# Cross-attention, self-attention and expert block on one core: first loads by quarter, queries a chunk earlier, second biases in one pass

## The chip, the core and the metric

One core of one Trainium2 chip runs one program. The metric is device microseconds per execution, lower is better. Before the change three timed runs took 554.31 to 556.1 us, with a median of 554.97.

## What is computed

Two batches of 128 latent rows `x` (width 512) pass three blocks, each with a residual. The reference, cut to its shape (LN is a layer norm without weights):

```python
# x: (2,128,512)   ctx: (2,2048,512)
x = x + xattn(LN(x), ctx, mask)      # 16 heads of 32; keys, values from 2048 context rows
x = x + attn(LN(x))                  # 16 heads, causal, 128 rows
h = LN(x)
p = softmax(h @ gate_w.T); comb = p kept for its two largest of 8, else 0
y = sum_e comb[e] * ((silu(h@w1[e]+b1[e]) * (h@w3[e]+b3[e])) @ w2[e] + b2[e])
y = y + the same for one shared expert (weight 1)
x = x + y
```

All data is float32. Precise products are made on TensorE from split parts: a value is cast to float32r (`_hi`), the remainder is kept as a second float32r part (`_lo`), and a product is the sum of hi*hi, hi*lo and lo*hi.

## The kernel before

The engines run five written-out programs (`@block.sync` for SP, `gpsimd` for POOL, `tensor` for PE, `scalar` for ACT, `vector` for DVE) tied by semaphores; nothing is scheduled by a planner. Within each engine the order is that of the text.

**Cross-attention** runs in four stages: two batches times two halves of 8 heads. The context comes in chunks of 256 rows, eight per stage (`NCH`), with three slots (`CS`). In a stage, `order(s)` (lines 287 to 314) lists the steps; all engines walk the same list and do their own part of each step. ("K", n) projects the keys of chunk n (24 products with 256 columns), ("V", n) its values, ("S", u) makes the scores of unit u (one head, half of the 2048 keys), ("E", u) their exp, ("A", g) transposes four 128x128 pieces of probabilities, ("O", g) multiplies them by the values. Unit u+2 uses the scores bank of unit u, so the scores of u+2 wait for the exp of u (line 681). DVE takes the maximum of the scores (line 1265), ACT makes the exp (line 1063). The pieces that A makes lie in three banks `TP`; ACT copies out the even ones (line 1049), DVE the odd ones (line 1311), and A of step g waits for the copy of step g-3 (line 706). ("W", n) and ("C", n) are the next stage's weight and chunk splits on POOL.

**The first stage** has extra steps: ("x", 0) transposes the normalised latents, ("q", n) projects two of the four column blocks of the queries (lines 615 to 623, 16 plain float32 products), ("split_q", n) splits them on ACT and DVE. SP then stores them to DRAM (`store_queries`, called in the step ("K", 1), line 430) and ACT loads them again in the layout that the scores need (`load_queries`, in the step ("load_q", 0)). A chunk of keys is stacked into `kst` for the scores by 12 transfers of SP for every two chunks (`stack_keys`). ACT issues the chunk loads (`load_c`) and the weight loads (`load_w`, in ("K", 1)) between its other work.

**First loads.** SP issues mask, chunk 0, the latents, chunk 1, the biases, the query weights, chunk 2; ACT issues the key and the value weights of stage 0 (lines 390 to 402 and 992 to 996). TensorE multiplies the identity by itself `WARM` times meanwhile. The first chunk and the first key weights are split by quarter (`first_quarter`, line 1214): ACT casts the chunk's quarter, DVE casts the weights' quarter and makes both remainders; K0's first half consumes them quarter by quarter. POOL makes the mask row (`mask_row`) and the remainders of chunks 1 to 3.

**After the last stage** come the output projection, the self-attention, the third norm and the experts. An expert is four `up` steps (48 products of 256 columns each) and a `down` step (24 products of 512 columns); in expert e its third up step is preceded by the `down` of expert e-1. The gate's weights `comb` are made by DVE in 15 steps (lines 1473 to 1488) while the first expert's up products run. TensorE transposes them (line 911) after the third up step of the first expert, and in the second expert `second_biases` (line 914) multiplies them by the nine rows of second biases `b2s` in plain float32. DVE adds each expert's output to `x1` (line 1501) and SP stores `x1` by batch (line 462). SP loads the experts' weights `eraw` once the last scores are done (line 450).

## Time and profile before

| what | us |
|---|---|
| median of three timed runs | 554.97 (554.31 to 556.1) |
| the profiled execution | 556.07 |
| its span, first to last instruction | 554.3 |
| TensorE busy in it | 538.2 |
| DVE, ACT, POOL busy in it | 355.3, 264.7, 86.4 |

The profile is of one execution. Its times are microseconds from the start of the span. A label like L582 is a line of the kernel before; TensorE products made by a helper all carry the helper's line (L582 `products`, L588 `plain`), so they are told apart by their tiles. TensorE's weight loads (PEld) run beside its products. Products are pipelined, so a product's record is longer than the distance to the next. Transfers are listed at the queue that issues them (SPq, ACTq).

### The profile page before, as it was taken

The page shows a single profiled execution, that of the slowest core. Times are in us where ns is not written, and L with a number is a line of the kernel's source. Part 1 is how long each engine was busy: PE and PEld are TensorE (multiplying, and loading weights), DVE is VectorE, ACT ScalarE, POOL GpSimd, SP SyncE. Part 2 cuts the span into 40 slices and gives each one's busy share as a digit, 9 for nine tenths or more (in the row PEclk, how much of TensorE's full clock was granted, in tenths as well). Part 3 has the DMA queues.
Part 4 walks back from the last instruction along what each step waited for, and adds up shares of the span by engine and source line. Part 5 has one row for each costly group of instructions (what it writes and reads, how often), then busy time and mean ns, then how long its engine had stood idle before and what let it go on. Part 6 is the DMA issues. An engine that isn't in the chain of part 4 may idle for free.

```text
span 554.3 us, 11726 instructions
## 1 busy us (share of the span) xinstructions
PE 538.2 (97%) x4790; PEld 489.6 (88%) x4790; DVE 355.3 (64%) x529; ACT 264.7 (48%) x463; POOL 86.4 (16%) x91
## 2 busy tenths in 40 slices
PE   7999899999999999999999999999999999999997
PEld 6999888999988999989999986785889999999996
DVE  7545677456775547674557685467757666676643
ACT  3214577123576134774224783664644555545521
POOL 4400571000742000822000002122000000000000
PEclk7999999999999999999999999999999999999999
DMA  8688933287922497722396794030434554655201
GB/s 305 183 239 234 241 88 106 77 214 202 233 79 73 113 243 183 185 77 70 88 218 143 213 383 199 11 144 1 153 133 171 189 193 151 227 161 218 76 1 38
DMA packets 34633, 86.64 MB, mean 156 GB/s; under 512 B 5373, under 2 KB 12541, under 8 KB 30344
## 3 DMA queue, kind: packets, MB, share of 16 engines
q1 hardware_dynamic: 25322, 66.18, 40.5%
q10 hardware_dynamic: 9264, 19.79, 11.5%
q8 instruction: 34, 0.56, 0.4%
q14 instruction: 13, 0.11, 0.1%
HBM read 59.20 MB, written 1.59 MB: 110 GB/s over the span
## 4 chain that ended last, share of the span: by engine, by line
PE 80%; DVE 8%; issue 5%; ACT 3%; DMA 3%; ACTq 1%; SPq 0%; DVEq 0%
PE TP L582 30%; PE O L582 12%; PE S L582 9%; PE TP L714 7%; PE O L729 5%; PE S L688 4%; PE TP L588 3%; PE S L588 3%; DVE nmx L1265 2%; ACT c_hi L1017 1%; PE S L865 1%; PE O L588 1%; DVE pt L1311 1%; DVE c_lo L1226 1%; DMA craw<-ctxT 1%
## 5 line engine op out<-in xcount | busy, mean ns | idle before, releaser
L1063 ACT ACTIVATE prob<-S,nmx 128x1024 f32<-128x1024 f32 x64 | 71.5, 1118 | 48.8 <-DVE nmx L1265 48.8
L1265 DVE TENSOR_REDUCE nmx<-S 128x1 f32<-128x1024 f32 x64 | 78.0, 1218 | 16.2 <-PE S L688 16.2
L582 PE MATMUL TP<-c_hi,w_hi 128*128 128x256 f32 x256 | 75.9, 297 | 4.9 <-DVE c_lo L1220 2.5
L582 PE MATMUL TP<-c_hi,w_lo 128*128 128x256 f32 x256 | 73.4, 287 | 0.0
L582 PE MATMUL TP<-c_lo,w_hi 128*128 128x256 f32 x256 | 73.4, 287 | 0.0
L714 PE MATMUL TP<-ident,prob 128*128 128x128 f32 x512 | 64.8, 275 | 2.6 <-DVE pt L1311 1.9
L714 PEld LDWEIGHTS TP<-ident,prob 128*128 128x128 f32 x512 | 57.2, 140 | 10.4 <-issue 4.3
L1377 DVE TENSOR_TENSOR e_lo<-eraw,e_hi 128x2048 fp32r<-128x2048 f32 x27 | 61.7, 2285 | 3.3 <-ACT e_hi L1115 3.2
L582 PE MATMUL TP<-x_hi,e_hi 128*128 128x256 f32 x208 | 58.7, 282 | 0.0
L582 PE MATMUL TP<-x_lo,e_hi 128*128 128x256 f32 x208 | 58.6, 282 | 0.0
L582 PE MATMUL TP<-x_hi,e_lo 128*128 128x256 f32 x208 | 58.5, 281 | 0.0
L582 PEld LDWEIGHTS TP<-c_hi,w_hi 128*128 128x128 f32 x256 | 49.8, 195 | 9.0 <-DVE c_lo L1226 4.4
L1226 DVE TENSOR_TENSOR c_lo<-craw,c_hi 128x1024 fp32r<-128x1024 f32 x19 | 23.3, 1225 | 51.9 <-ACT c_hi L1017 51.9
L1311 DVE COPY pt<-TP 128x512 f32<-128x512 f32 x64 | 43.1, 686 | 17.6 <-PE TP L714 17.6
L1115 ACT CAST e_hi<-eraw 128x2048 fp32r<-128x2048 f32 x27 | 51.2, 1906 | 5.2 <-PE S L582 5.0
L582 PEld LDWEIGHTS TP<-c_lo,w_hi 128*128 128x128 f32 x256 | 50.1, 196 | 0.4
L582 PEld LDWEIGHTS TP<-c_hi,w_lo 128*128 128x128 f32 x256 | 50.0, 195 | 0.0
L1049 ACT COPY pt<-TP 128x512 f32<-128x512 f32 x64 | 37.2, 587 | 17.4 <-PE TP L714 17.1
L688 PE MATMUL S<-kst,qst 97*128 97x512 f32 x128 | 43.5, 421 | 0.5 <-ACT prob L1063 0.5
L1292 DVE TENSOR_SCALAR pt<-TP,bias_x 128x256 fp32r<-128x256 f32 x64 | 27.9, 478 | 19.7 <-PE TP L582 19.6
L582 PEld LDWEIGHTS TP<-x_lo,e_hi 128*128 128x128 f32 x208 | 39.5, 190 | 0.4
L582 PEld LDWEIGHTS TP<-x_hi,e_hi 128*128 128x128 f32 x208 | 39.4, 190 | 0.3
(191 smaller groups left out, 1210.2 us busy)
## 6 DMA issues: line engine op xcount, KB each, us to landing
eraw<-w SPq DMA_DIRECT2D x27, 1024.0 KB, 4.7
kst<-pt SPq DMA_DIRECT2D x192, 128.0 KB, 3.6
craw<-ctxT ACTq DMA_DIRECT2D x29, 512.0 KB, 4.4
wraw<-xwT ACTq DMA_DIRECT2D x8, 512.0 KB, 5.5
craw<-ctxT SPq DMA_DIRECT2D x3, 512.0 KB, 8.3
qst<-q_parts SPq DMA_DIRECT2D x18, 64.0 KB, 2.3
prob<-xwT SPq DMA_DIRECT2D x1, 1024.0 KB, 9.0
q_parts<-prob SPq DMA_DIRECT2D x2, 512.0 KB, 4.4
```

What stands on the lines that cost most here:

```text
L582: mm = nc.tensor.matmul(out_ap, l, r, start=(ic == 0 and n == 0), stop=(ic == IC - 1 and n == 2))
L588: mm = nc.tensor.matmul(out_ap, a(ic), b(ic), start=(ic == 0), stop=(ic == IC - 1))
L688: mm = nc.tensor.matmul(S[:, 2 * (u % 2) + n, :], qst[0:KROWS, h // HPC, h % HPC, :], kst[0:KROWS, h // HPC, h % HPC, keys], start=True, s ...
L714: mm = nc.tensor.transpose(TP[:, g % TB, (2 * k + hl) * P:(2 * k + hl + 1) * P], home(2 * p + hl)[:, keys], ident[:, :])
L1049: nc.scalar.copy(pt_of(g), TP[:, g % TB, :]).then_inc(pt_out[0], 1)
L1063: nc.scalar.activation(home(h), S[:, 2 * (u % 2):2 * (u % 2) + 2, :].rearrange("p n k -> p (n k)"), ACT.Exp, bias=nmx[one], accum_out=den[ ...
L1115: nc.scalar.copy(e_hi(slot)[:, k], eraw[:, k]).then_inc(e_hi_made, 1)
L1226: nc.vector.tensor_tensor(c_lo[:, n], craw[:, n], f32(c_hi[:, n]), ALU.subtract).then_inc(c_made[c], 1)
L1265: nc.vector.tensor_reduce(nmx[:, h // HPC, half, h % HPC:h % HPC + 1], S[:, 2 * (u % 2):2 * (u % 2) + 2, :].rearrange("p n k -> p (n k)"), ...
L1292: i = nc.vector.tensor_scalar(part[0][:, o].bitcast(F32R), TP[:, n % 2, o * CK:(o + 1) * CK], bias_x[:, 1, oc:oc + 1], None, ALU.add)
L1311: nc.vector.tensor_copy(pt_of(g), TP[:, g % TB, :]).then_inc(pt_out[1], 1)
L1377: nc.vector.tensor_tensor(e_lo(slot)[:, k], eraw[:, k], f32(e_hi(slot)[:, k]), ALU.subtract).then_inc(e_made, 1)
```

## The change

- **First loads.** SP issues chunk 0 as four quarters and then the value weights; ACT issues only the key weights, as two halves. ACT casts the quarters of both; DVE makes only the two remainders. One of the two square roots of the first norm on ACT comes ahead of the cast of chunk 1. POOL's mask row waits for the first weight split. `WARM` is 8 instead of 11.
- **Order of the first stage.** The second query step and both query splits come ahead of K2 instead of behind it; SP stores the queries in the step ("q", 1). The scores begin behind K5 instead of ahead of it, so that S5 comes behind V6, directly ahead of A0. The other stages keep their order. The weights of stage 1 are loaded in K5 instead of K1.
- **Second biases.** The nine bias rows are loaded three times into rows 0, 32 and 64 of a cleared tile; POOL makes float32r parts of them (hi, hi, lo) and of `comb` (hi, lo, hi). TensorE transposes the parts (96 columns) after the fourth up step of the first expert, and one float32r product per batch with 96 rows gives the biases. SP waits for POOL's memset before these loads.
- **End.** The last expert's output for the second batch is made, added and stored in two column halves, in two banks (`down_parts`).

```diff
@@ -75,12 +75,14 @@
 KROWS = 3 * HD + 1
-WARM = 11
+WARM = 8
 WARM_ROWS = (5, 3)
...
 GATE_STEPS = 3 + 6 * B
+
+KG = 3 * HD
 FC = 4
@@ -182,7 +184,9 @@
         ebs = sb("ebs", [P, 2, NE, FC], F32, late)
-        b2s = sb("b2s", [NE, D], F32, late)
+        b2s = sb("b2s", [KG, D], F32, late)
+        b2p = sb("b2p", [KG, D], F32R, late)
+        combp = sb("combp", [P, B, KG], F32R, late)
         causal = sb("causal", [P, T], F32, late)
...
@@ -249,6 +253,9 @@
+        first_craw_in = [sem(f"first_craw_in_{ic}") for ic in range(IC - 1)] + [craw_in[0]]
+        first_wraw_in = [sem("first_wraw_in"), wraw_in[0]]
+
         s_mm, nmx_made, exp_done = sem("s_mm"), sem("nmx_made"), sem("exp_done")
...
@@ -289,15 +297,22 @@
-                out = [("K", 0), ("V", 0), ("x", 0), ("K", 1), ("q", 0), ("K", 2), ("q", 1), ("split_q", 0), ("split_q", 1),
+                out = [("K", 0), ("V", 0), ("x", 0), ("K", 1), ("q", 0), ("split_q", 0), ("q", 1), ("split_q", 1), ("K", 2),
                        ("V", 1), ("load_q", 0)]
...
                        ("V", 1), ("fold", s - 1)]
-            out += [("K", 3), ("V", 2), ("K", 4), ("V", 3), ("S", 0), ("E", 0), ("K", 5), ("S", 1), ("E", 1),
-                    ("V", 4), ("S", 2), ("E", 2), ("K", 6), ("S", 3), ("E", 3), ("K", 7), ("S", 4), ("E", 4), ("W", 0),
-                    ("V", 5), ("C", 0), ("S", 5), ("E", 5), ("V", 6), ("C", 1), ("A", 0), ("A", 1), ("S", 6),
+            if s == 0:
+
+                out += [("K", 3), ("V", 2), ("K", 4), ("V", 3), ("K", 5), ("S", 0), ("E", 0), ("V", 4), ("S", 1), ("E", 1),
+                        ("K", 6), ("S", 2), ("E", 2), ("K", 7), ("S", 3), ("E", 3), ("W", 0), ("V", 5), ("C", 0), ("S", 4), ("E", 4),
+                        ("V", 6), ("C", 1), ("S", 5), ("E", 5)]
+            else:
+                out += [("K", 3), ("V", 2), ("K", 4), ("V", 3), ("S", 0), ("E", 0), ("K", 5), ("S", 1), ("E", 1),
+                        ("V", 4), ("S", 2), ("E", 2), ("K", 6), ("S", 3), ("E", 3), ("K", 7), ("S", 4), ("E", 4), ("W", 0),
+                        ("V", 5), ("C", 0), ("S", 5), ("E", 5), ("V", 6), ("C", 1)]
+            out += [("A", 0), ("A", 1), ("S", 6),
                     ("A", 2), ("A", 3), ("E", 6), ("S", 7), ("E", 7), ("V", 7), ("W", 1), ("C", 2), ("S", 8)]
@@ -378,6 +393,12 @@
+        def down_parts(e, slot, b):
+
+            if isinstance(e, int) and e == NE - 1 and b == B - 1:
+                return [(2 * slot + b + 2 * n, slice(n * D // 2, (n + 1) * D // 2)) for n in range(2)]
+            return [(2 * slot + b, slice(0, D))]
+
         def up_bank(f):
@@ -389,7 +410,9 @@
                 sp.dma_start(mask_u, mask).then_inc(mask_in, 16)
-                sp.dma_start(craw[:, 0], ctxT[0, 0]).then_inc(craw_in[0], 16)
+                for ic in range(IC):
+                    sp.dma_start(craw[:, 0, ic], ctxT[0, 0][:, ic]).then_inc(first_craw_in[ic], 16)
+                sp.dma_start(wraw[:, 1], xwT[2][:, :, 0:HW]).then_inc(wraw_in[1], 16)
                 sp.dma_start(x_a, x.rearrange("b t d -> t b d")).then_inc(x_in, 16)
@@ -426,8 +449,8 @@
                         stack_keys(s, n)
-                        if s == 0 and n == 1:
-                            store_queries()
+                    elif what == "q" and n == 1:
+                        store_queries()
@@ -446,7 +469,9 @@
             sp.dma_start(ebs[:, :, :, :], eb).then_inc(ffn_small_in, 16)
-            sp.dma_start(b2s[:, :], eb2).then_inc(ffn_small_in, 16)
+            sp.wait_ge(parts_zero, 1)
+            for part in range(3):
+                sp.dma_start(b2s[part * HD:part * HD + NE, :], eb2).then_inc(b2_in, 16)
             sp.wait_ge(s_mm, STAGES * UNITS)
@@ -458,9 +483,10 @@
             for b in range(B):
-                sp.wait_ge(acc_step, B * NE + b + 1)
-                sp.dma_start(out[b], x1[:, b, :]).then_inc(out_stored, 16)
-            sp.wait_ge(out_stored, 16 * B)
+                for n, (_bank, cols) in enumerate(down_parts(NE - 1, 0, b)):
+                    sp.wait_ge(acc_step, B * NE + b + n + 1)
+                    sp.dma_start(out[b][:, cols], x1[:, b, cols]).then_inc(out_stored, 16)
+            sp.wait_ge(out_stored, 16 * (B + 1))
@@ -488,7 +514,9 @@
             def mask_row():
+
                 pool.wait_ge(mask_made, 1)
+                pool.wait_ge(w_made, 1)
                 nc.gpsimd.tensor_scalar(mask_nan[:, 0:1], mask_nan[:, 0:1], -3.0e38, 10.0, ALU.mult, ALU.mult).then_inc(mask_made, 1)
@@ -556,6 +584,7 @@
             pool.wait_ge(v_mm, STAGES * NCH)
+            nc.gpsimd.memset(b2s[:, :], 0.0).then_inc(parts_zero, 1)
             nc.gpsimd.memset(causal[:, :], 0.0).then_inc(consts, 1)
@@ -569,6 +598,22 @@
                                         ALU.mult).then_inc(ss_normed, 1)
+
+
+            pool.wait_ge(b2_in, 48)
+            nc.gpsimd.tensor_copy(b2p[:, :], b2s[:, :]).then_inc(b2_split, 1)
+            pool.wait_ge(b2_split, 1)
+            third = slice(2 * HD, KG)
+            nc.gpsimd.tensor_tensor(b2p[third, :], b2s[third, :], f32(b2p[third, :]), ALU.subtract).then_inc(b2_split, 1)
+
+            pool.wait_ge(b2_split, 2)
+            nc.gpsimd.memset(f32(combp[:, :, :]), 0.0).then_inc(parts_zero, 1)
+            pool.wait_ge(parts_zero, 2)
+            pool.wait_ge(gate_step, GATE_STEPS)
+            for part in (0, 2):
+                nc.gpsimd.tensor_copy(combp[:, :, part * HD:part * HD + NE], comb[:, :, :]).then_inc(comb_split, 1)
+            pool.wait_ge(comb_split, 2)
+            nc.gpsimd.tensor_tensor(combp[:, :, HD:HD + NE], comb[:, :, :], f32(combp[:, :, 0:NE]), ALU.subtract).then_inc(comb_split, 1)
...
@@ -906,15 +951,16 @@
-                pe.wait_ge(gate_step, GATE_STEPS)
+                pe.wait_ge(comb_split, 3)
                 for b in range(B):
-                    mm = nc.tensor.transpose(S[0:NE, 0, b * T:(b + 1) * T], comb[:, b, :], ident[:, :])
+                    mm = nc.tensor.transpose(S[0:KG, 0, b * T:(b + 1) * T], f32(combp[:, b, :]), ident[:, :])
                 mm.then_inc(combT_mm, 1)
...
                 pe.wait_ge(combT_out, 1)
+                pe.wait_ge(b2_split, 2)
                 for b in range(B):
-                    mm = nc.tensor.matmul(S[:, B + b, :], combT[:, b * T:(b + 1) * T], b2s[:, :], start=True, stop=True)
+                    mm = nc.tensor.matmul(S[:, B + b, :], combT[:, b * T:(b + 1) * T], b2p[:, :], start=True, stop=True)
                 mm.then_inc(b2_mm, 1)
@@ -964,11 +1010,12 @@
                 for b in range(B):
-                    mm = products(S[:, 2 * slot + b, :],
-                                  lambda ic: (g_hi[:, slot, ic, b * T:(b + 1) * T], g_lo[:, slot, ic, b * T:(b + 1) * T]),
-                                  lambda ic: (e_hi(slot)[:, 2, ic, :], e_lo(slot)[:, 2, ic, :]),
-                                  *([inner_ready] if b == 0 else []))
-                    mm.then_inc(y_mm, 1)
+                    for bank, cols in down_parts(e, slot, b):
+                        mm = products(S[:, bank, cols],
+                                      lambda ic: (g_hi[:, slot, ic, b * T:(b + 1) * T], g_lo[:, slot, ic, b * T:(b + 1) * T]),
+                                      lambda ic: (e_hi(slot)[:, 2, ic, cols], e_lo(slot)[:, 2, ic, cols]),
+                                      *([inner_ready] if b == 0 else []))
+                        mm.then_inc(y_mm, 1)
@@ -979,7 +1026,7 @@
                         gate()
-                    if f == 2 and first_one:
+                    if f == 3 and first_one:
                         weights_transposed()
@@ -989,6 +1036,11 @@
         def _(act):
+            def load_first_keys():
+                for half in range(2):
+                    parts = slice(2 * half, 2 * half + 2)
+                    act.dma_start(wraw[:, 0, parts], xwT[1][:, parts, 0:HW]).then_inc(first_wraw_in[half], 16)
+
             def load_w(s):
@@ -1017,17 +1069,20 @@
             def first():
-                load_w(0)
+                load_first_keys()
...
                 nc.scalar.activation(std[:, 0:1], epsc[:, 0:1], ACT.Sqrt)
-                act.wait_ge(craw_in[0], 16)
                 for ic in range(IC):
+                    act.wait_ge(first_craw_in[ic], 16)
                     nc.scalar.copy(c_hi[:, 0, ic], craw[:, 0, ic]).then_inc(first_c, 1)
+                    if ic % 2 == 0:
+                        act.wait_ge(first_wraw_in[ic // 2], 16)
+                    nc.scalar.copy(w_hi[:, 0, ic], wraw[:, 0, ic]).then_inc(first_w, 1)
                 split_w()
+                ln_sqrt(0, 0)
                 split_c(0, 1)
-                for b in range(B):
-                    ln_sqrt(0, b)
+                ln_sqrt(0, 1)
                 split_c(0, 2)
@@ -1072,7 +1127,8 @@
                             load_c(s + 1, n + CS - NCH)
-                        if n == 1 and not last:
+
+                        if n == (5 if s == 0 else 1) and not last:
                             load_w(s + 1)
...
@@ -1212,13 +1268,12 @@
             def first_quarter(ic):
-                nc.vector.tensor_copy(w_hi[:, 0, ic], wraw[:, 0, ic]).then_inc(first_w, 1)
+                dve.wait_ge(first_c, ic + 1)
+                nc.vector.tensor_tensor(c_lo[:, 0, ic], craw[:, 0, ic], f32(c_hi[:, 0, ic]), ALU.subtract).then_inc(
+                    first_rest if ic < IC - 1 else c_made[0], 1)
                 dve.wait_ge(first_w, ic + 1)
...
                     first_rest if ic < IC - 1 else w_made, 1)
-                dve.wait_ge(first_c, ic + 1)
-                nc.vector.tensor_tensor(c_lo[:, 0, ic], craw[:, 0, ic], f32(c_hi[:, 0, ic]), ALU.subtract).then_inc(
-                    first_rest if ic < IC - 1 else c_made[0], 1)
...
@@ -1496,16 +1549,17 @@
                 for b in range(B):
-                    dve.wait_ge(y_mm, B * e + b + 1)
                     dve.wait_ge(acc_step, B * (e + 1))
-                    nc.vector.scalar_tensor_tensor(x1[:, b, :], S[:, 2 * slot + b, :], comb[:, b, bass.ds(e, 1)],
-                                                   x1[:, b, :], ALU.mult, ALU.add).then_inc(acc_step, 1)
+                    for n, (bank, cols) in enumerate(down_parts(e, slot, b)):
+                        dve.wait_ge(y_mm, B * e + b + n + 1)
+                        nc.vector.scalar_tensor_tensor(x1[:, b, cols], S[:, bank, cols], comb[:, b, bass.ds(e, 1)],
+                                                       x1[:, b, cols], ALU.mult, ALU.add).then_inc(acc_step, 1)
...
                         dve.wait_ge(combT_mm, 1)
-                        nc.vector.tensor_copy(combT[:, :], S[0:NE, 0, 0:TOK]).then_inc(combT_out, 1)
+                        nc.vector.tensor_copy(combT[:, :], S[0:KG, 0, 0:TOK]).then_inc(combT_out, 1)
                     dve.wait_ge(silu_made, FC * e + f + 1)
```

## Rows read from the trace of the kernel before

**Rows 1.** The page, busy time, share of the span, instructions of each engine.
```profile
PE 538.2 (97%) x4790; PEld 489.6 (88%) x4790; DVE 355.3 (64%) x529; ACT 264.7 (48%) x463; POOL 86.4 (16%) x91
```

**Rows 2.** TensorE's waits: who waited for whom, us in total, times, longest us.
```profile
PE TP L582 <- DVE c_lo L1220: 2.5, 1, 2.5
PE TP L582 <- DVE c_lo L1226: 2.3, 4, 1.4
```

**Rows 3.** Windows, one expert: us, busy by engine (instructions), granted clock, DMA share, GB/s.
```profile
450.00:467.00 17.00, 17.00 (x121) 15.93 (x120) 11.38 (x13) 8.78 (x11) 0.00 (x0) 1.00 0.54 189
```

**Rows 4.** Timeline of the start: start us, us, engine, operation [idle before <-releaser].
```profile
1.57 4.21 PE L767 MATMUL S<-ident 128*128 128x128 f32 x22 [1.57 <-POOL ident L536]
...
5.85 1.32 ACT L1026 CAST c_hi<-craw 128x256 fp32r<-128x256 f32 x4 [2.25 <-DMA craw<-ctxT]
...
12.26 2.45 POOL L470 TENSOR_TENSOR c_lo<-craw,c_hi 128x1024 fp32r<-128x1024 f32 x1 [5.02 <-ACT c_hi L1017]
```

**Rows 5.** The chain that ended last, in order of time: start us, us, what.
```profile
6.38 1.02 DVE w_hi L1215
...
8.24 3.01 PE TP L582 x9
...
11.33 6.52 PE TP L582 x39
17.85 0.87 PE S L611 x8
18.72 2.87 PE TP L582 x24
21.59 3.46 PE S L588 x16
...
34.08 4.97 DMA q_parts<-prob
...
42.67 5.71 DMA craw<-ctxT
...
413.03 1.91 PE S L917 x4
...
545.33 5.70 PE S L582 x24
```

**Rows 6.** Windows of the start, columns as in rows 3.
```profile
1.30:4.70 3.40, 3.13 (x14) 3.13 (x15) 2.91 (x2) 1.49 (x2) 1.92 (x11) 1.00 0.65 236
4.70:8.10 3.40, 1.09 (x10) 0.89 (x8) 1.68 (x3) 1.32 (x4) 2.28 (x3) 1.00 1.06 379
...
11.50:14.90 3.40, 3.40 (x17) 3.40 (x18) 2.97 (x5) 0.97 (x2) 2.45 (x1) 0.50 0.55 222
```

**Rows 7.** Timeline of TensorE in stage 0, ahead of S2 and K7.
```profile
53.14 0.74 PE L688 MATMUL S<-kst,qst 97*128 97x512 f32 x2 [0.50 <-ACT prob L1063]
...
58.64 0.39 PE L582 MATMUL TP<-c_hi,w_hi 128*128 128x256 f32 x1 [1.44 <-DVE c_lo L1226]
```

**Rows 8.** Transfers into kst: timeline of SP, and landing in a quiet stretch.
```profile
22.53 8.63 SPq L412 DMA_DIRECT2D kst<-pt  x12
...
kst<-pt SPq DMA_DIRECT2D x2, 128.0 KB, 2.5
```

**Rows 9.** Timelines of ACT and DVE around the first transposes of stage 0.
```profile
65.41 1.11 ACT L1063 ACTIVATE prob<-S,nmx 128x1024 f32<-128x1024 f32 x1 [1.62 <-DVE nmx L1265]
...
68.97 0.59 ACT L1049 COPY pt<-TP 128x512 f32<-128x512 f32 x1
...
69.97 1.22 DVE L1265 TENSOR_REDUCE nmx<-S 128x1 f32<-128x1024 f32 x1
```

**Rows 10.** Timeline at the transposes of the gate's weights.
```profile
404.12 0.10 PEld L911 LDWEIGHTS S<-ident,comb 128*9 128x9 f32 x2 [0.34 <-DVE comb L1487]
```

**Rows 11.** Timeline of the end, DVE's last sum.
```profile
551.06 0.75 DVE L1501 SCALAR_TENSOR_TENSOR x<-S,comb,x 128x512 f32<-128x512 f32 x1 [2.00 <-PE S L582]
```

**Rows 12.** Timelines of POOL and ACT behind the last stage.
```profile
336.27 0.20 POOL L559 MEMSET causal<- 128x128 f32 x1
...
354.65 1.88 ACT L1115 CAST e_hi<-eraw 128x2048 fp32r<-128x2048 f32 x1
```

More of the change, by code:

```diff
@@ L200, in perceiver_kernel @@
         comb = sb("comb", [P, B, NE], F32, late)
-        combT = sb("combT", [NE, TOK], F32, late)
+        combT = sb("combT", [KG, TOK], F32R, late)
         self_ = ExitStack()
@@ L272, in perceiver_kernel @@
             sem(n) for n in ("gate_mm", "gate_step", "gate_exp", "combT_mm", "combT_out", "b2_mm", "acc_step"))
+        b2_in, parts_zero, b2_split, comb_split = (sem(n) for n in ("b2_in", "parts_zero", "b2_split", "comb_split"))
         eraw_in = [sem(f"eraw_in_{n}") for n in ("w1", "w3", "w2")]
@@ L900, in gate @@
             def gate():
-                pe.wait_ge(ffn_small_in, 48)
+                pe.wait_ge(ffn_small_in, 32)
                 pe.wait_ge(xT_out, 3 * B)
@@ L1174, in expert @@
                     act.wait_ge(h_mm, FC * e + f + 1)
-                    act.wait_ge(ffn_small_in, 48)
+                    act.wait_ge(ffn_small_in, 32)
                     nc.scalar.activation(silu[:, f % 2, :], up_bank(f)[:, 0:TOK], ACT.Silu,
@@ L1231, in first @@
                 nc.vector.tensor_reduce(mask_nan[:, 0:1], mask_u, AX.X, ALU.min).then_inc(mask_made, 1)
-                dve.wait_ge(wraw_in[0], 16)
-                dve.wait_ge(craw_in[0], 16)
                 for ic in range(IC):
```

## The prediction

> **What bounds the kernel now.** I read the page's busy line first, then TensorE's waits, the windows, the chain of waits, and the timelines of the stretches that the change touches. TensorE is busy 538.2 of 554.3 us, the engines that feed it much less [rows 1]: what the change is worth is TensorE work removed and TensorE holes closed. The holes named in the waits are few: 2.5 us before the first products (to the first c_lo), and four waits for c_lo later, the longest 1.4 [rows 2]. In the expert part a 17 us window is 17.00 us busy [rows 3]: work taken off TensorE there is time saved.
>
> The profiled execution took 556.07 us, its span 554.3, so 1.77 lie around it. The three timed runs have a median of 554.97, 1.1 below the profiled one. I take the gain from the span and subtract it from the median.
>
> **The start.** Before, the first chunk (512 KB) is on hand at 5.85, where ACT's first c_hi cast begins [rows 4], the key weights (512 KB) at 6.38, where DVE's first w_hi begins [rows 5]. DVE does three operations per quarter (w_hi, w_lo, c_lo), and TensorE follows it: nine products, three quarters, take 3.01 from 8.24, 1.00 per quarter [rows 5]. The first half of K0 ends at 11.33, K0 and V0 at 17.85, 8 transposes (0.87) follow, K1 starts at 18.72, by its first record some 0.2 earlier [rows 5]. From 5.78, where the warm-up products end [rows 4], to 8.24 TensorE has nothing to do. Its granted clock is 1.00 in the window before 8.1 and 0.50 in the one that ends at 14.9, the 2.4 and the 1.2 GHz levels; 17 records in 3.40 us there are 0.20 to 0.21 per product [rows 6], K1's 24 in 2.87 are 0.12, the upper level again [rows 5].
>
> After, the two queues begin with just the megabyte that K0 needs. 236 GB/s over 1.3 to 4.7 are 0.80 MB, 379 GB/s follow [rows 6], so the half megabyte of weight half 0 and two chunk quarters has moved at about 4.0, all of it at 5.4. Before, the same megabyte was seen 0.5 to 1.0 later than that. So quarter 0 stands at 4.8, half 1 of the weights at 6.4. ACT now makes both casts; four quarter casts took 1.32 [rows 4], 0.31 to 0.40 each. DVE keeps two of its three operations, 0.35 each. Quarter 0: cast to 5.2, w_lo to 5.6, products at 5.65. Quarter 1: 6.35. Quarter 2 waits for half 1: 6.4 + 0.4 + 0.4, 7.25. Quarter 3: 8.0. First half of K0 done at 8.65 instead of 11.33: 2.7 earlier.
>
> Then 12 products of K0 and 24 of V0 follow. WARM falls from 11 to 8: 22 records took 4.21 [rows 4], so 16 take 3.1 and end near 4.7, and the hole is about 1 us instead of 2.46. What the clock does after it is the term that the trace doesn't show. If it falls at 8.1 and is back by about 11.5, 13 products go at 0.21 and 23 at 0.12, V0 ends at 14.2. If it stays up: 13.0. If it stays low to 14.9 as before: 15.8. What is late next is a floor: the second chunk is still the third half megabyte or later on its queue; its c_hi on ACT (1.32 at most, the four quarter casts together) now stands behind the value weights' split and the first square root, near 11 to 12.1, and its c_lo on POOL takes 2.45 [rows 4], so K1 can't start before 14.7. The mask row, which moves behind the first w_lo on POOL, runs from about 8 to 10.6, before that c_lo, and delays only the mask's way through DRAM, whose reader (the first scores) is 30 us off. With 0.87 for transposes K1 starts at 15.2 against 18.5. **Gain 3.3**, from 1.5 (quarters half a microsecond late, clock low to 14.9) to 3.8 (floor).
>
> Quarters are a risk by the Trainium skill, DMA: Bandwidth & Descriptors, Rules for kernel authors, which wants many small transfers made into one large one. The trace doesn't bear out a fixed price that adds up: twelve 128 KB transfers into kst are issued in 8.63 us, while one of them takes 2.5 to land in a quiet stretch [rows 8].
>
> **Queries, and the scores put off.** Before, stage 0 has two holes: 0.67 before S2 at 53.14 (its label says 0.50, since the drain of the last product is counted) and 1.6 before K7 at 58.64 [rows 7], 2.26 together. K7's is the end of a line: ACT waits for q_parts (4.97), issues six query loads to 42.67, the chunk load queued behind them takes 5.71 [rows 5], and c_hi, c_lo and the next chunk's follow late. After, q1 stands before K2: it is done at 15.2 + 2.87 + 2 x 3.46 [rows 5] = 25.0, its split 2.4 later; SP, whose twelve issues for the K1 stack (8.63) now begin near 18.5, is free at 27.1 to 27.8. The store lands near 32.7, ACT's six loads are out at 36.3, chunk 6 is on hand at 42.0, just when V3 ends and releases its slot. So neither the first scores nor K6 waits. For K7 I count from the start of K5: K5 2.87, S0 0.47, V4 2.87, S1 0.47, K6 2.87, S2 0.47: K7 is reached at 10.0. DVE's key copies end at 4.85, the maximum (1.22) at 6.0, the exp (1.11) at 7.1 [rows 9], v copy and c_hi at 8.6, c_lo at 9.85. It just fits; I give it 0 to 0.6.
>
> New is the end of V6: S5 now stands right before A0. A3 reuses the buffer that ACT copies out for A0, and that copy is behind E5 on ACT: maximum 1.22, exp 1.11, copy 0.59 with their gaps, 3.5 us after S5 starts [rows 9]. TensorE reaches A3 after S5, A0, A1, S6, A2: 0.47 + 0.79 + 0.54 + 0.43 = 2.2. **A new wait of 1.27**, hidden only as far as something else is late. Net gain 2.26 - 1.27 = **1.0**, from 0.2 to 2.2. Moving load_w(1) to K5 takes a megabyte off the crowded early queue; POOL reads it after V5, some 10 us later. Cost nothing.
>
> **Second biases.** The plain float32 products take 1.91; 24 products of 512 columns take 5.70, 0.23 each [rows 5], so two split products take 0.46, plus up to 0.4 of restart. **Gain 1.3** (1.0 to 1.45). The transposes moved behind the fourth up product no longer wait for the last gate step, a hole of 0.34 [rows 10]: **0.3**. POOL's three small operations, of the size of a 0.20 memset [rows 12], need about 0.3 each with their waits from 404.1, so the parts stand at 405.1 and TensorE asks at 406.7.
>
> The added wait on SP (for POOL's memset) holds the b2 loads and the expert loads queued behind them. POOL comes to it after the factors, where causal's memset stands at 336.27, so the expert loads go out near 338.3. Their first reader is ACT's cast at 354.65 [rows 12], 16 us later; three megabytes at 379 GB/s [rows 6] need 8 and a landing. Cost nothing; uncovered it would cost at most the 8 us by which these loads move. POOL's split of b2 runs near 381, where DVE copies out of PSUM, and I charge nothing.
>
> **The end.** The last block in halves: 24 products of 0.12 instead of 12 of 0.23, +0.15; the last DVE sum of 0.75 [rows 11] becomes about 0.4; the store behind it stays. **0.2** (0 to 0.4).
>
> **Sum:** 3.3 + 1.0 + 1.3 + 0.3 + 0.2 = 6.1; 554.97 - 6.1 = 548.9 us (span 548.2).
>
> **Rivals.** (1) *The start gives half*: the clock stays low as long as before, quarters come late: 1.5 + 1.0 + 1.3 + 0.3 + 0.2 = 4.3, so 550.7. For it: the clock was low for some 6.7 us after a hole; against it: a hole less than half as long. The Trainium skill, TensorE: Matmul & The Clock Gate, What's actually happening, says that the number of slow matmuls at a start varies between runs of one kernel; one profile can't show that. (2) *Everything closes*: clock up, no wait at A3: 3.8 + 2.2 + 1.45 + 0.3 + 0.3 = 8.0, 546.9. (3) *Quarters land one behind the other*, each paying 2.5 us [rows 8]: the last at 1.2 + 10 = 11.2, first half of K0 at 12.6, K1 0.3 later than now: 6.1 - 3.6 = 2.5, 552.5. [...] (4) *The exps never catch up*, slower than before: stage 0 enters the transposes one exp later, and each of the nine scores S7 to S15 waits 0.8 for the exp two before it, 7.2 in all: 6.1 - 7.2 = -1.1, 556.1, and 557.9 with the weak start. It decides if the waits go on behind V7; against it, V7 gives ACT and DVE 2.87 us to work off 1.2.
>
> **How the numbers follow.** Forecast 0.57, (1) 0.22, (2) 0.13, (3) 0.04, (4) 0.04. The forecast's own bounds are about 547.5 to 550; with (1) and (2) in it the range is 546.2 to 551.6. 0.3%, about what a measurement of this kernel tells from no change, is 1.7 us: 553.3 to 556.6. Half of (4) falls within it, and with the tail of (3) I say same 0.05, slower 0.02, faster 0.93.
>
> **What would show it.** First products near 5.7, the first half of K0 done at 8.7, K1 near 15.2, second biases of half a microsecond, no c_lo wait before K7, a wait of about 1.3 for ACT's pt copy at the fourth transposes of stage 0, expert windows as full as before. It is wrong if K1 starts after 17, if K6 or K7 still waits for c_lo, or if scores wait again and again in stage 0.

## The result, and the profile after

Median of 13 runs on one chip: 551.06 us, the kernel before 554.94 there; ratio 0.9942, 95% interval 0.9924 to 0.996. The forecast was 548.9: the direction is right and the gain too small, 3.9 us by the medians instead of 6.1. By the median the time lies just inside the range, whose end is 551.6; by the ratio, which weighs every run, it is 0.9942 of 554.97, or 551.75, just outside, and the gain is 3.2. The profiled execution took 550.59, its span is 548.8.

The page of the kernel after, busy line [rows 1], and TensorE's longest waits [rows 2] (us in total, times, longest):

```profile
PE 533.7 (97%) x4794; PEld 487.2 (89%) x4794; DVE 354.4 (65%) x526; ACT 266.0 (48%) x467; POOL 89.9 (16%) x98
```
```profile
PE TP L759 <- ACT pt L1104: 2.0, 5, 1.3
...
PE S L656 <- DVE prob L1258: 1.4, 1, 1.4
PE TP L627 <- DVE w_lo L1275: 1.4, 2, 1.2
PE TP L627 <- DVE c_lo L1281: 0.9, 3, 0.3
```

The c_lo waits of 2.5 and 1.4 are gone. In their place stand three, of which the forecast had the last: for quarter 1 (w_lo L1275, 1.2), for the norm of the latents (prob L1258, 1.4), and for ACT's pt copy (1.3). The same three in the timeline of the kernel after, with what makes them (start us, us, engine, operation [idle before <-releaser]) [rows 4, 5, 7]:

```profile
5.62 0.58 PE L627 MATMUL TP<-c_hi,w_hi 128*128 128x256 f32 x1 [0.27 <-DVE w_lo L1275]
7.79 0.39 PE L627 MATMUL TP<-c_hi,w_hi 128*128 128x256 f32 x1 [1.17 <-DVE w_lo L1275]
16.09 0.66 PE L656 MATMUL S<-ident,prob 128*128 128x128 f32 x4 [1.44 <-DVE prob L1258]
16.50 0.37 PE L627 MATMUL TP<-c_hi,w_hi 128*128 128x256 f32 x1
...
67.06 0.66 PE L759 MATMUL TP<-ident,prob 128*128 128x128 f32 x4 [1.25 <-ACT pt L1104]
...
409.59 0.69 PE L963 MATMUL S<-b2p,combT 96*128 96x512 f32 x2
...
4.37 0.41 ACT L1078 CAST c_hi<-craw 128x256 fp32r<-128x256 f32 x1 [1.13 <-DMA craw<-ctxT]
6.54 0.40 ACT L1078 CAST c_hi<-craw 128x256 fp32r<-128x256 f32 x1 [1.47 <-DMA craw<-ctxT]
...
9.80 1.23 DVE L1268 TENSOR_TENSOR w_lo<-wraw,w_hi 128x1024 fp32r<-128x1024 f32 x1 [0.71 <-ACT w_hi L1062]
12.40 0.74 DVE L1258 TENSOR_SCALAR prob<-prob,mv,rstd 128x512 f32<-128x512 f32 x1
14.52 1.51 DVE L1258 TENSOR_SCALAR prob<-prob,mv,rstd 128x512 f32<-128x512 f32 x1
546.16 0.48 DVE L1555 SCALAR_TENSOR_TENSOR x<-S,comb,x 128x256 f32<-128x256 f32 x1 [0.81 <-PE S L627]
...
9.91 2.95 POOL L524 TENSOR_SCALAR pt<-aT,mask_nan 2x2048 fp32r<-2x2048 uint8 x1 [0.17 <-POOL mask_nan L522]
13.39 2.36 POOL L496 TENSOR_TENSOR c_lo<-craw,c_hi 128x1024 fp32r<-128x1024 f32 x1 [0.52 <-ACT c_hi L1069]
```

The first product stands at 5.62 (forecast 5.65), but quarter 1 lands 2 us after quarter 0, so the second waits until 7.79. K1 starts at 16.50 instead of 18.48 [rows 5]. Windows of the start, kernel after (us, busy by engine, granted clock, DMA share, GB/s) [rows 6]:

```profile
1.30:4.70 3.40, 3.13 (x14) 3.13 (x15) 2.91 (x2) 1.82 (x4) 1.88 (x10) 1.00 0.70 220
4.70:8.10 3.40, 1.97 (x9) 1.38 (x8) 1.88 (x6) 1.93 (x8) 0.00 (x0) 1.00 1.02 336
...
11.50:14.90 3.40, 3.15 (x27) 2.91 (x25) 2.54 (x8) 1.65 (x3) 2.88 (x2) 1.00 0.74 300
```

The clock stays at its upper level. The transfers move 220 and 336 GB/s where before had 236 and 379; over all profiles of the study the first of these windows shows no difference (220 to 238 in nine with quarters, 212 to 241 in five with one transfer), the second a small one (334 to 365 against 364 to 379).

### The profile page after: what moved, and what is told of

The parts are those of the page before. It is cut to its first block, busy times and chain, and to the rows that moved or that the text cites. A ratio compares the mean times of both kernels' runs of the same rounds, so it can differ in the third digit from the quotient of the medians.

```text
span 548.8 us, 11744 instructions
## 1 busy us (share of the span) xinstructions
PE 533.7 (97%) x4794; PEld 487.2 (89%) x4794; DVE 354.4 (65%) x526; ACT 266.0 (48%) x467; POOL 89.9 (16%) x98
## 3 DMA queue, kind: packets, MB, share of 16 engines
q10 hardware_dynamic: 8752, 19.27, 11.5%
## 4 chain that ended last, share of the span: by engine, by line
PE 82%; DVE 7%; issue 4%; ACT 3%; DMA 2%; SPq 2%; DVEq 0%; ACTq 0%
PE TP L627 32%; PE O L627 12%; PE S L627 9%; PE TP L759 7%; PE O L774 5%; PE S L733 3%; PE TP L633 3%; PE S L633 3%; DVE nmx L1318 2%; PE S L910 1%; PE O L633 1%; SPq L435 1%; DVE pt L1364 1%; ACT c_hi L1069 1%; DMA kst<-pt 1%
## 5 line engine op out<-in xcount | busy, mean ns | idle before, releaser
L627 PE MATMUL TP<-c_hi,w_hi 128*128 128x256 f32 x256 | 74.7, 292 | 2.4 <-DVE w_lo L1275 1.4
L627 PEld LDWEIGHTS TP<-c_hi,w_hi 128*128 128x128 f32 x256 | 48.9, 191 | 6.1 <-DVE c_lo L1281 2.6
L627 PEld LDWEIGHTS TP<-x_hi,e_lo 128*128 128x128 f32 x208 | 39.7, 191 | 0.0
```

What stands on the lines that cost most here:

```text
L627: mm = nc.tensor.matmul(out_ap, l, r, start=(ic == 0 and n == 0), stop=(ic == IC - 1 and n == 2))
```

## The experiments

Twelve kernels in three groups, each on one chip beside the kernel before: after_again, old_start, start_only and a3fix (before: 555.21); tail_only, order_only, old_order and mask_mid (555.0); after_third, w1_back, w5_only and one_load_mid (555.11). Ratios are to those runs. One reading goes through all of them, so it stands here: from TensorE's timelines, the start of K1's first product, the start of the eight ident transposes that end stage 0 (L737 before), and the difference, the length of the stage.

| kernel | ratio [95%] | K1 | stage 0 ends | length |
|---|---|---|---|---|
| before | 1 | 18.48 | 105.18 | 86.70 |
| tail_only | 0.9957 [0.9944, 0.9969] | 18.28 | 103.83 | 85.55 |
| order_only | 1.0011 [0.9999, 1.0023] | 19.22 | 104.79 | 85.57 |
| old_start (order + tail) | 0.9955 [0.9941, 0.9968] | 18.66 | 106.53 | 87.87 |
| start_only | 1.0019 [1.0, 1.0039] | 15.83 | 106.00 | 90.17 |
| old_order (start + tail) | 0.9982 [0.997, 0.9993] | 15.55 | 105.27 | 89.72 |
| w5_only | 0.9984 [0.9965, 1.0004] | 15.36 | 106.43 | 91.07 |
| w1_back | 1.002 [1.0008, 1.0032] | 17.68 | 109.14 | 91.46 |
| after | 0.9942 [0.9924, 0.996] | 16.50 | 102.20 | 85.70 |
| after_again | 0.9909 [0.9896, 0.9923] | 17.43 | 103.13 | 85.70 |
| after_third | 0.9946 [0.9927, 0.9965] | 16.27 | 102.04 | 85.77 |
| a3fix | 0.9905 [0.989, 0.992] | 17.42 | 103.31 | 85.89 |
| mask_mid | 0.9944 [0.9922, 0.9965] | 15.82 | 101.47 | 85.65 |
| one_load_mid | 0.9915 [0.9902, 0.9927] | 15.64 | 101.42 | 85.78 |

Two cautions for reading it. The kernel after gave 0.9909 in one group and 0.9942 and 0.9946 in others, with intervals that don't meet; so times are compared within a group where possible. And a profile is one execution, sometimes a long one: those of after_again, old_start, a3fix and w1_back took 2.9, 2.05, 1.9 and 1.5 more than their medians. Pairs that share all of stage 0 differ by 1.15 (before, tail_only), 2.3 (order_only, old_start) and 0.45 (start_only, old_order), so a length that differs by 2.3 or less from another shows nothing by itself.

**The kernel again (after_again, after_third).** No edit.

> The changed kernel once more, to see how far its executions spread and what a second profile shows. Theory A (the start is worth little in most executions, because the kernel before usually starts at the upper clock and then waits for the norm of the latents): 551 us in the median, first K1 product near 16.5 as in the first profile. Theory B (the first loads land at very different times from one execution to the next, and the slow executions lose up to 4 us there): again a spread of some 4 to 5 us, and a second profile with another time for the second quarter. Theory C (the spread is born later, in the query store and the chunk loads of stage 0): K1 at the same time in both profiles, and another wait ahead of K5 to K7.

550.02. Its profiled execution, of 552.91, was the slowest of its five, and shows two differences from the one above. DVE and POOL, timeline of after_again:

```profile
9.24 2.88 DVE L1268 TENSOR_TENSOR w_lo<-wraw,w_hi 128x1024 fp32r<-128x1024 f32 x1 [0.98 <-ACT w_hi L1062]
13.51 0.55 DVE L1258 TENSOR_SCALAR prob<-prob,mv,rstd 128x512 f32<-128x512 f32 x1
15.43 1.53 DVE L1258 TENSOR_SCALAR prob<-prob,mv,rstd 128x512 f32<-128x512 f32 x1
...
9.09 1.96 POOL L524 TENSOR_SCALAR pt<-aT,mask_nan 2x2048 fp32r<-2x2048 uint8 x1 [0.17 <-POOL mask_nan L522]
```

Here the mask row begins 0.15 ahead of w_lo, takes 1.96, and w_lo ends 1.07 after it: one waited for nearly the whole of the other. In the profile above w_lo begins 0.11 ahead, takes 1.23, and the mask row waits, 2.95. The Trainium skill, SBUF — State Buffer, Who interferes with whom, says that a DVE instruction with two SBUF inputs contends with a POOL instruction that reads SBUF, that such contention is an exclusive lock, and that issue order decides who blocks. Both profiles agree with it: from the first's start to the second's end it is 3.06 and 3.03, where one behind the other, 1.23 and 1.96, would be 3.19.

What the lock costs shows when the landing of the loads is taken out. From the start of ACT's cast of the second quarter (L1078 in the kernel after) to K1 it is 9.7 to 10.2 where w_lo came first or the mask row stood elsewhere (after, after_third, start_only, old_order, w5_only, mask_mid), and 11.7 in all three where the mask row came first (after_again, a3fix, w1_back). So the lost race costs 1.7. In after_again the quarter came 0.8 earlier than in the profile above (cast at 5.72 instead of 6.54), and K1 stands only 0.93 later. after_third was expected to show one of the two cases, and did: w_lo 1.22, mask row 2.92, K1 at 16.27, stage 85.77, and a median of 551.07.

The other 1.4 us of after_again lie behind stage 0. Its scores waited for the key stack (waits of after_again, 75 to 345 us; the profile above has none there), and 0.6 less went to c_lo than above, so that 1.2 of the 1.4 are seen:

```profile
PE S L733 <- DMA kst<-pt: 1.8, 2, 1.0
```

**The start alone, and all but the start.**

```
start_only: before + quarter loads, splits by quarter, WARM = 8, mask row
            behind the first split of weights; order, store and tail of before
old_start:  after with WARM = 11, craw[:, 0] in one transfer, load_w(0),
            splits and mask row as before
```

> The kernel before with the new start alone. Theory A: 554, 1 us below before. The forecast's term: 551.7. Theory B: a spread of 4 to 5 us as in the changed kernel, with a median near 554. Theory C: no more spread than before.

> The changed kernel with the start of the kernel before (loads, casts, mask row, warm-up); order, second biases and end stay changed. Theory A: about 1 us above the changed kernel, so 552, with K1 near 17.6 when the clock stays up. The forecast's own term (3.3 for the start): 554. Theory B: the spread of the changed kernel is gone, all executions within 2 us. Theory C: the spread stays.

The start alone gained nothing, 556.97. K1 starts 2.65 earlier than before, and the stage is 3.5 longer. Chain of waits of start_only:

```profile
31.46 8.45 DMA q_parts<-prob
43.22 5.97 DMA craw<-ctxT
```

The store of the queries takes 8.45, 4.97 before [rows 5], and ends at 39.91 where it ended at 39.05. Without the start the kernel took 552.86: in the whole, the start is worth the difference to the kernel after, 0.5% or 2.6 us in the same group, 0.1% or 0.5 to 0.7 us by the ratios of the other two. The profile of old_start is a long one: its wait at A3 is 2.05, and the granted clock behind it 0.61 in the 3.4 us from 69.3, which no other profile of this order shows at that place.

**The wait at A3 taken out (a3fix).**

```
-  ("V", 6), ("C", 1), ("S", 5), ("E", 5)] + [("A", 0), ("A", 1), ("S", 6), ("A", 2), ("A", 3), ...
+  ("V", 6), ("C", 1)] + [("A", 0), ("A", 1), ("S", 5), ("E", 5), ("A", 2), ("S", 6), ("A", 3), ...
```

> The changed kernel with S5 and E5 put behind A1 in the first stage, so that ACT copies out A0 ahead of the fifth exp. If the wait of 1.25 us at the fourth transposes comes from that order, as forecast, it is gone and the time is 1.2 us below the changed kernel. Rival: TensorE then waits for the fifth exp at S7 instead and the time is the same.

550.24, the same as after_again on that chip. The wait of 1.25 went, and this one came, as the rival had it (timeline of a3fix):

```profile
68.54 0.73 PE L734 MATMUL S<-kst,qst 97*128 97x512 f32 x2 [1.34 <-ACT prob L1119]
```

The exp is late by that much either way; the order only decides who waits for it. This profile also shows what the clock is worth in the start, which is that of the kernel after: it lost the race above, TensorE stood 1.83 for w_lo, and the granted clock fell (windows and timeline of a3fix):

```profile
11.50:14.90 3.40, 2.74 (x17) 2.74 (x18) 2.88 (x7) 1.25 (x3) 0.62 (x1) 0.77 0.65 270
14.90:18.30 3.40, 3.40 (x24) 3.40 (x24) 3.02 (x6) 1.93 (x3) 3.40 (x2) 0.73 0.50 176
...
15.41 1.53 DVE L1259 TENSOR_SCALAR prob<-prob,mv,rstd 128x512 f32<-128x512 f32 x1
17.42 0.37 PE L628 MATMUL TP<-c_hi,w_hi 128*128 128x256 f32 x1
```

K1 starts at 17.42, as in after_again (17.43), where the same race was lost and the clock stayed at 1.00. In all nine profiles of the start with quarters K1 begins 0.46 to 0.48 behind the end of the second norm row (here 15.41 + 1.53), whether the clock was low (a3fix, w1_back) or not.

**The other parts alone.**

```
tail_only:  before + split second biases, combination weights by parts, last stores in halves
order_only: before + order(0), store_queries() at ("q", 1), load_w(s + 1) at n == 5
old_order:  after with the order(0), store and load_w of before
```

> The change's second biases, combination weights and last stores alone; start and first stage are those of the kernel before. By the forecast's terms 1.3 + 0.3 + 0.2 = 1.8 us under the kernel before, 553.4 where that takes 555.2. Read from the two profiles instead, the lead of the changed kernel grew by 0.5 to the fourth up product, by 1.15 to the first down product and by 0.84 from there to the end, together 2.5: 552.7. Rival: the part products add a wait of their own that the early stages' lead hides, and the tail alone is worth under 0.8: above 554.4.

> The kernel before with the first stage's new order, with the query store moved and with the next weights' load at the sixth chunk; old start, old tail. The forecast's term: 1.0 under the kernel before, 554.2 where that takes 555.2 (two holes of 2.26 closed, one of 1.27 opened). Rival: the run with the old start, which holds order and tail together, gained only 2.3 and showed a wait of 2.0 ahead of the transposes instead of 1.27; if the tail alone is worth 2.5, the order alone is worth nothing, 555 to 555.5.

> The changed kernel with the first stage's order, query store and weight load of the kernel before: new start and new tail. If the parts add up: start alone was 1.8 slower than before, the tail gives 1.8 to 2.5, so about 554.5 to 555.2. If the new start is only spoiled by where the old order stores the queries, the same wait for qst of some 1.7 us and the same longer waits for chunk splits (c_lo, 2 us and more) are seen as in the run of the start alone. Rival (the start is worth 2 us whatever the order): 551 to 551.5, with no wait for qst.

The tail alone gives 2.4 (0.43% of 555.0), more than the forecast's 1.8. The order alone gives nothing, or costs 0.6. Start and tail together give 1.0, less than the tail alone: in the old order the new start costs 1.4. The waits of tail_only, 35 to 75 us, say what there was for the order to close:

```profile
PE TP L615 <- DVE c_lo L1261: 1.2, 1, 1.2
```

This stage is that of the kernel before, but here only 1.2 is lost in it, where the forecast read 2.26 [rows 7]; order_only has no such wait, and one of 1.3 at A3 instead.

**The load of the next weights.**

```
w1_back (from after):      -  if n == (5 if s == 0 else 1) and not last:
                           +  if n == 1 and not last:
w5_only (from old_order):  -  if n == 1 and not last:
                           +  if n == (5 if s == 0 else 1) and not last:
```

> The changed kernel, only the next stage's weights loaded again at K1 instead of the sixth chunk. Theory: with the new start the first stage is held by the transfers that run from 16 to 46 us (their share of the DMA engines 0.9 to 1.1 in the old order), and moving 1 MB out of that stretch is what lets the new start through. Then the first stage takes 87.5 to 89 instead of 85.7 from K1's first product, waits for c_lo of 2 to 3 us come back, and the time is 552.5 to 553.5. Rival: it is the order of products (queries ahead, scores put off) that does it, and the time stays at 550 to 551.5.

> New start and new tail, the first stage's order of before, only the next stage's weights loaded at the sixth chunk. Without that move this kernel took 553.8 and waited 3.0 for c_lo, 1.2 for qst and 0.4 for prob in the first stage, which took 89.7 from K1's first product. Theory (transfers): the waits for c_lo fall to 1.2 to 1.6 as in the run of the tail alone and that for qst shrinks under 1; the stage takes 86 to 87.5; 551 to 552. Rival (the order decides): still 553.5 to 554, with the wait for qst unchanged.

The largest single effect of the study: with this one line put back the kernel takes 556.62, 5.5 us more than after_third by the medians and 4.1 by the ratios, and is slower than before. Chain of waits, TensorE's timeline and windows of w1_back:

```profile
30.89 10.52 DMA q_parts<-prob
46.00 0.95 ACT c_hi L1069
46.97 1.24 DVE c_lo L1280
48.25 5.49 PE TP L627 x24
```
```profile
48.25 0.58 PE L627 MATMUL TP<-c_hi,w_hi 128*128 128x256 f32 x1 [3.28 <-DVE c_lo L1280]
```
```profile
45.50:48.90 3.40, 0.65 (x3) 0.65 (x4) 1.93 (x3) 1.93 (x3) 0.00 (x0) 0.71 1.11 239
48.90:52.30 3.40, 3.40 (x18) 3.40 (x18) 1.83 (x4) 1.92 (x2) 0.00 (x0) 0.50 1.00 330
52.30:55.70 3.40, 3.40 (x23) 3.32 (x23) 2.24 (x6) 0.41 (x1) 0.00 (x0) 0.78 0.21 82
```

The megabyte of weights, issued ahead of the store, moves with it: the store takes 10.52 and ends at 41.41. ACT waits for it in order, issues its six query loads behind it, and only then makes the casts of a chunk queued behind them, at 46.0. TensorE stands for 3.28, and its granted clock falls to 0.50, the 1.2 GHz level, and is up again only after 52.3: the 24 products at 48.25 take 5.49, where such 24 take 2.87 at the upper level [rows 5]. Hole and clock together come to 5.9, about the 5.8 by which the stage is longer in this profile.

What the load does to the store is seen across the kernels. ACT issues the load at 20.1 to 20.7 in the four with the old order and the load at K1, whenever K1 begins; the store goes out as the queries are done (timelines of before, then start_only, ACT and SP):

```profile
20.27 1.23 ACTq L996 DMA_DIRECT2D wraw<-xwT  x2
33.70 0.82 SPq L418 DMA_DIRECT2D q_parts<-prob  x2
...
20.09 1.53 ACTq L1007 DMA_DIRECT2D wraw<-xwT  x2
31.06 0.92 SPq L423 DMA_DIRECT2D q_parts<-prob  x2
```

The store takes 4.97 in before and 4.46 in tail_only, where it goes out late, but 8.45, 8.31 and 10.52 in start_only, old_order and w1_back, which issue it at 30.2 to 31.1. With only the load moved (w5_only against old_order) it takes 3.56.

But the load's place is not enough: w5_only, with the load moved and the products in the old order, took 554.23, no better than old_order (553.84). Its c_lo wait fell from 3.0 to 1.4 and the wait for qst went, as the theory of the transfers says, and another came (timeline of w5_only, and its chain of waits):

```profile
69.73 0.65 PE L752 MATMUL TP<-ident,prob 128*128 128x128 f32 x4 [3.56 <-ACT pt L1097]
```
```profile
57.71 11.28 DMA kst<-pt
```

The last stack of keys takes 11.28. Over 45 to 75 us a transfer of a stack lands in 7.4 in the median, 3.6 in old_order, whose load runs earlier. ACT's copies into pt wait for the stack, so the A steps wait for ACT. In the kernel after, where K5 to K7 stand earlier against the scores, the stack of the chain takes 5.75 from 65.90 and the wait at A3 is 1.25; that the order of the products makes this difference is read from these rows, not tested by itself. So here the rival was right too: beside the new start, load and order are needed together, neither gives the gain alone. The load moved alone under the old start, and the new order with the old start and the load at K1, were not run.

**The start's own floor.**

```
mask_mid (from after):     -  mask_row() ahead of rest_c(0, 1), with pool.wait_ge(w_made, 1)
                           +  mask_row() between rest_c(0, 1) and rest_c(0, 2), without it
one_load_mid (from that):  -  for ic in range(IC): sp.dma_start(craw[:, 0, ic], ctxT[0, 0][:, ic])
                           +  sp.dma_start(craw[:, 0], ctxT[0, 0])
```

> The changed kernel with POOL's mask row behind the rest of chunk 1 instead of behind the first split of weights. If POOL and DVE hold each other up in the start (the split w_lo of the value weights took 2.88 in one profile of the changed kernel, where the mask row began 0.15 us before it, and 1.23 in the other, where it began 0.11 earlier and the mask row took 2.95 instead of 1.96), w_lo takes 1.23 here, V's first products don't wait for it, K1's first product stands at 16.5 or a little before, and the executions scatter less, about 549.7 to 550. The second norm row still takes 1.5 beside POOL's rest of chunk 1. Rival: the scatter comes from the stacking of keys (scores that wait for kst by 1 to 2 us); then it stays at 549.7 to 553.

> As the run with POOL's mask row behind the rest of chunk 1, but chunk 0 by one transfer instead of four quarters; the rest of the new start stays. Theory: the quarters' short rows cost transfer rate and land chunk 1 and the latents later, so that one transfer puts the first product later (6.2 to 6.6 instead of 5.5) and yet K1's first product no later than the 15.82 of that run, since K1 waits for the latents' norm and chunk 1; time as there, 550 to 551. Rival: the quarters' earlier start carries through, and K1 stands 0.5 to 1 later, 551 to 552.

mask_mid: w_lo takes its 1.2, K1 starts at 15.82, the earliest so far, and the median of 550.82 is not told apart from the kernel after; two of its six runs took 553.4 and 553.9, so the lock isn't all that scatters them. one_load_mid: the first product comes 1.1 later than in mask_mid, and K1 0.18 earlier. Timeline and windows of one_load_mid:

```profile
6.62 0.39 PE L625 MATMUL TP<-c_hi,w_hi 128*128 128x256 f32 x1 [1.31 <-DVE w_lo L1273]
15.64 0.37 PE L625 MATMUL TP<-c_hi,w_hi 128*128 128x256 f32 x1
...
5.36 0.40 ACT L1076 CAST c_hi<-craw 128x256 fp32r<-128x256 f32 x1 [2.13 <-DMA craw<-ctxT]
...
13.43 1.62 DVE L1256 TENSOR_SCALAR prob<-prob,mv,rstd 128x512 f32<-128x512 f32 x1
```
```profile
1.30:4.70 3.40, 3.13 (x14) 3.13 (x15) 2.91 (x2) 1.49 (x2) 1.88 (x10) 1.00 0.78 236
4.70:8.10 3.40, 2.00 (x11) 1.34 (x10) 2.30 (x7) 2.74 (x9) 0.00 (x0) 1.00 1.07 379
```

The whole chunk is on hand at 5.36, when the kernel after has one quarter and waits until 6.54 for the next (5.53 to 6.12 in the other eight profiles with quarters). The norm ends at 15.05, and 549.91 us (549.59 to 551.52, five runs) is the lowest median of the study, 0.3% under after_third in the same group (0.9915 [0.9902, 0.9927] against 0.9946 [0.9927, 0.9965]; the intervals just touch). It differs from after_third in two edits, the mask row and the one transfer, and mask_mid stood in another group, so the share of each isn't shown. Its granted clock was low in the start too, 0.57 from 8.1 to 11.5.

## Why the prediction was right in direction and wrong in size

**The base.** The forecast read its holes in an execution that took 1.1 more than the median, and said so, but took the holes as those of every execution. They weren't: the same stage took 85.55 from K1 on in tail_only and 86.70 in the profile read.

**The sum.** The tail alone gives 2.4, the whole 3.0 to 5.1 by the three ratios. So start and order together, with the load's new place, bring 0.6 to 2.7, where the sum had 3.3 + 1.0.

**The start, 3.3: the step that failed.** The forecast took K1's earlier start, by a floor that was too low, and carried it unchanged to the end. In the whole the start is worth 0.5 to 2.6. Three parts of it:
- Quarter 1 was put at 6.35 and came at 7.79. The forecast had two chunk quarters moved at about 4.0; the second was on hand at 6.54, and in the other profiles at 5.53 to 6.12. The rates explain little of it, 220 instead of the 236 used.
- The clock stayed up in the profile after, which the forecast's best case had. It gave nothing: the floor named was chunk 1's c_lo, at 14.7, and the floor met was the norm of the latents, which the forecast didn't follow. Its second row operation, 0.55 alone, takes 1.51 beside POOL's c_lo and ends at 16.03. In the kernel before it ended at 16.9 with K1 at 18.48, so the norm by itself came only 0.9 earlier. The c_lo named ended at 15.75, so that floor was a microsecond low as well. The mask row, which was to delay only the mask, adds 1.7 where it wins the race with w_lo. The norm row in the timeline of DVE, kernel before:

```profile
16.38 0.55 DVE L1202 TENSOR_SCALAR prob<-prob,mv,rstd 128x512 f32<-128x512 f32 x1
```

- An earlier K1 isn't an earlier stage. Four kernels that start K1 at 15.4 to 17.7, but lack the order or the load's new place, end stage 0 at 105.3 to 109.1, no earlier than before.

**The order, net 1.0.** The trace of its own wait was exact: 1.27 forecast, 1.25 measured at A3, by the same copy behind E5. Alone the order is worth nothing (1.0011 [0.9999, 1.0023]): the holes that it closes are 1.2 in the other profile of this stage (tail_only), not 2.26, and the one that it opens is 1.3. Beside the new start, order and load's place together shorten the stage from 89.7 to 85.7 in the profiles; by the ratios of old_order and the kernel after they are worth 2.0 to 4.1.

**The load of weights, "cost nothing".** Right as a cost, wrong as a reading: it was listed as an edit without effect, and without it the change is slower than before. The megabyte had been in the stretch from 20 us on all along; before, the store of the queries went out late enough, at 33.7, to take only 4.97. Whatever brings the store forward, the new start or the new order, brings it, with the load at K1, to where it takes 8.3 to 10.5. The forecast asked what the moved load collides with in its new place, not what it stops colliding with in the old.

**The tail, 1.8.** Too small: 2.4 by its own run. In the profiles the second biases' products take 0.69 instead of 1.98, a gain of 1.29 (forecast 1.3, with up to 0.4 for a restart that no row priced; 0.69 is what the two products took in all); the way from stage 0's end to them is 0.39 shorter (forecast 0.3 for the moved transposes). The end was sized 0.2 and gave 0.61: from TensorE's last product's end to the span's end there were 3.28, now 2.67. Its last DVE sum takes 0.48 instead of 0.75 [rows 11]; the other 0.34 lie behind it, where the store carries half the columns, which the forecast left out. The later loads of the experts cost nothing, as forecast.

**The rivals.** (1), a start worth half, is nearest in its number (550.7), and that is luck: its reason, a low clock, wasn't met in the profile after, and where it was (0.77 and 0.73 from 11.5 to 18.3 in a3fix, 0.69 and 0.81 in w1_back) K1 still stood 0.48 behind the norm. (2) fell by the wait at A3 and by the norm. (3) fell: a quarter lands behind another only once, by 2.2 here and 1.1 to 1.8 in the other profiles. (4) fell: stage 0 shows one wait of 1.25 and none over 0.2 behind it.

**What stays open.** The 25 runs of the kernel after lie between 549.6 and 554.9, those of before between 554.0 and 556.6. One of the longer ones was profiled: of its 2.3 us over the first profile, 0.93 are there at K1 (1.7 by the lock, 0.8 back by an earlier quarter) and 1.2 in waits behind stage 0. That the others have the same causes isn't shown, nor why the ratio was 0.9909 in one group and 0.9946 in another.

## What to carry to other kernels

A gain at the start is only worth what the next queues let through: follow each waiting engine's whole queue, and the bytes under way, to the end of the stage before the gain is added to the sum. Parts of a change that share a queue don't add; here start and order were each worth nothing alone. Size holes from more than one execution: a stage's length between two fixed products shows in a table what a list of waits hides.

## What the runs showed of the hardware

- DVE's split with two SBUF inputs and POOL's mask row excluded each other for nearly whole instructions: 1.23 and 2.95, or 2.88 and 1.96, by who began a tenth of a microsecond earlier. DVE's statistics, one input, took 0.69 wholly beside POOL's c_lo and 0.68 with POOL idle (kernel before, 12.40 and 14.92); the norm's row operation took 0.55 with POOL idle and 1.51 to 1.73 beside c_lo in the kernel after.
- Of four transfers of 128 KB only one quarter was on hand when one of 512 KB was whole: the second came at 5.53 to 6.54 in nine profiles, the whole chunk at 5.36 in one_load_mid, in the same place of the same queue.
- The same store of the queries took 3.56 to 10.52, by what else was under way.
- Behind a hole of 3.28 on TensorE the granted clock was 0.50 from 48.9 to 52.3: 24 products took 2.62 more than at the upper level, so that the clock nearly doubled the price of the hole.
